# Local attention: first operands loaded during the stage that stores them, and key rows split evenly in chunks

## The chip, the core and the metric

One of the eight cores of one Trainium2 chip. The metric is the device time of one execution in microseconds (us). Each engine has its own instruction stream: TensorE (PE; its weight loads PEld), VectorE (DVE), ScalarE (ACT), GpSimd (POOL) and SyncE (SP), which issues most DMAs. They meet only at semaphores. "SPq" and "ACTq" in the profile are DMA issues of SP and ACT.

## What is computed

Four layers on an image of 2 x 64 x 64 tokens with 256 channels. Layers 0 and 2 are local attentions with 8 heads of 32 channels (7 x 7 and 3 x 3 neighbours), each with its MLP; layer 1 filters in the frequency domain; layer 3 is a global attention. Of layer 0, cut to what matters (layer 2 has the same form with K = 3 and an arsinh norm in place of the layer norm):

```python
B, H, W, C = 2, 64, 64, 256; NH, K, HD = 8, 7, 32
xn = _ln(x, ln1_w, ln1_b)
qkv = (xn @ qkv_w.T + qkv_b).reshape(B, H, W, 3, NH, HD)
q, k, v = ...
k_nb = k[:, :, ih, iw, :].reshape(B, NH, H, W, K * K, HD)
v_nb = v[:, :, ih, iw, :].reshape(B, NH, H, W, K * K, HD)
attn = softmax(einsum('bnijd,bnijkd->bnijk', q * HD ** -0.5, k_nb))
out = einsum('bnijk,bnijkd->bnijd', attn, v_nb)
x = shortcut + (out @ proj_w.T + proj_b)
```

## The kernel before

The program is a chain of `Phase` blocks. Each allocates its SBUF tiles and semaphores, runs one block of code per engine, clears its semaphores and ends in a barrier of all engines; tiles are freed at the end of their phase. For layers 0 and 2 the order is front stage (`f0`, `f2`), local attention (`l0`, `l2`), tail.

**Front stage** (`front_phase`, L117). 8192 tokens in 16 groups of 512. Per group: VectorE normalises x (`norm`, L386; x is in two buffers), TensorE transposes it (L283), ScalarE scales and splits it in a high and a low f16 part, TensorE multiplies with the weights, ScalarE and GpSimd split queries and keys into `f_qks` (L352, L353, L265), VectorE splits the values into `f_vs` (`split`, L427 to L445). VectorE's order is norm(g+1), split(g), norm(g+2), split(g+1). TensorE does the transposes of group g+1 between the q/k matmuls and the V matmuls of group g.

SP's queue in this stage is a loop (L235) that for each group g waits until x's buffer is free, loads x of group g+2 (L210), waits for the values of g and stores them (L221), then waits for and stores four blocks of queries and keys, 256 KB each (L227). At the end it waits for all stores. q and k go to `qk_local`, values with their low parts to `v_local` in DRAM.

**Local attention** (`local_attention_phase`, L851). Heads are taken one by one for each of the two images, 32 patches of 8 x 16 tokens per head, 512 steps in all. The keys of a patch are a window of `wr` x `wc` tokens: 14 x 22 for the 7 x 7 layer, 10 x 18 for the 3 x 3 layer. They lie in `NC` chunks of at most 128 partitions, cut by `window(k)` (L819): 5 + 5 + 4 rows (110, 110, 88 keys) and 7 + 3 rows (126, 54 keys). One step: scores = q.k plus the mask (L1004, L1008), row maximum (L1088), GpSimd scales it to the bias (L1124), exp (L1064), transposes by chunk (L1014), a high part (L1070) and a low part (L1093) of the probabilities, and two value matmuls per chunk (L1034, L1036). TensorE runs scores(s+3), transposes(s), values(s-2).

Loads: a head's queries and keys are 8 DMAs of 256 KB (`load_head`; two heads in SBUF). The values of 4 heads (a group) are gathered per patch and chunk by `load_window` (L931), 32 x NC DMAs a group; two groups in SBUF (`vwin`). At the start of the stage SP issues part of head 0, windows, the rest of head 0, windows, head 1, windows; ScalarE issues the identity (L1055), masks (L935) and the last chunk of each window, between its exps. From then on SP stores a head in two parts (L980), loads head n+2 and a quarter of the next group's windows (`load_part`).

Of the kernel before, what the change touches and what calls it, by code (L numbers as in the profile page):

```python
# [116 lines left out]
def front_phase(nc, name, kind, x, ident, w_qkv, b_qk, b_v, gamma, beta, qk_out, v_out, heads,  # L117
                q_patches, group_affine=None, xn_out=None):
# [12 lines left out]
    with Phase(nc, name) as ph:  # L131
# [6 lines left out]
        aux = ph.sb("aux", [P, TPG, C])  # L138
        root = ph.sb("root", [P, TPG, C])
# [5 lines left out]
        ab = [ph.sb(f"ab{u}", [P, 2, C]) for u in range(2)]  # L145
# [673 lines left out]
def window(k):  # L819

    wr, wc = PR + k - 1, PC + k - 1
    rows = P // wc
    return wr, wc, rows, -(-wr // rows)


def patch_origin(t, k):
# [24 lines left out]
def local_attention_phase(nc, name, qk, v, ident, masks, out, heads, k, scale):  # L851
# [31 lines left out]
    with Phase(nc, name) as ph:  # L883
        idt = ph.sb("ident", [P, P])
        idb = ph.sb("identb", [P, P], BF16)
        mask = ph.sb("mask", [P, 9, keys], BF16)
        q4 = [ph.sb(f"q{u}", [P, S], F16) for u in range(2)]
        k4 = [ph.sb(f"k{u}", [P, H, W], F16) for u in range(2)]
        vwin = [ph.sb(f"v{x}", [P, PATCHES * NC, HG * vw], F16) for x in range(NHG)]
# [36 lines left out]
        def load_window(eng, b, x, t, ch):  # L926

            img = v[b * S:(b + 1) * S, x * HG * vw:(x + 1) * HG * vw].rearrange("(r c) f -> r c f", c=W)
            _, _, r0, c0 = patch_origin(t, k)
            n, a = rows_of(ch), r0 + cr * ch  # L930
            eng.dma_start(vwin[x][0:n * wc, t * NC + ch, :],  # L931
                          img[a:a + n, c0:c0 + wc, :]).then_inc(v_loaded[x][t * PARTS // PATCHES], 16)

        def load_mask(eng, vr):
            eng.dma_start(mask[:, 3 * vr:3 * vr + 3, :],  # L935
                          masks[3 * vr:3 * vr + 3].rearrange("v p n -> p v n").bitcast(BF16)).then_inc(mask_in[vr], 16)

        @block.sync
        def _(sp):
            flat = lambda x: x[:, :, :].rearrange("p r c -> p (r c)")  # L940

            def load_head(n, u, first_q=0, last_q=S, first_k=0, last_k=S, done=None):
                done = done or head_loaded[u]
                b, h = n // heads % B, n % heads
                channels = slice(h * hd, (h + 1) * hd)
                for x in range(4):
                    sp.dma_start(q4[u][hd * x:hd * (x + 1), first_q:last_q],
                                 qk[0, channels, x % 2, b * S + first_q:b * S + last_q]).then_inc(done, 16)
                for x in range(4):
                    sp.dma_start(flat(k4[u])[hd * x:hd * (x + 1), first_k:last_k],  # L950
                                 qk[1, channels, x // 2, b * S + first_k:b * S + last_k]).then_inc(done, 16)

            def load_part(n):

                group, part = (n + 1) // HG + 1, (n + 1) % HG
                if group < B * NHG:
                    for t in range(part * PATCHES // HG, (part + 1) * PATCHES // HG):
                        for ch in range(NC):
                            load_window(sp, group // NHG, group % NHG, t, ch)


            def load_first(ts):
                for t in ts:
                    for ch in range(NC - 1):
                        load_window(sp, 0, 0, t, ch)

            load_head(0, 0, 0, EARLY_TOKENS, 0, EARLY_ROWS * W, first_loaded)
            load_first(range(4))
            load_head(0, 0, EARLY_TOKENS, S, EARLY_ROWS * W, S)
            load_first(range(4, PATCHES // 2))  # L970
            load_head(1, 1)
            load_first(range(PATCHES // 2, PATCHES))
            load_part(-1)
            for n in range(B * heads):
# [6 lines left out]
                if n + 2 < B * heads:  # L981
                    load_head(n + 2, u)
# [5 lines left out]
        def _(pe):  # L988
            pe.wait_ge(consts_in, 16)
            pe.wait_ge(consts, CONSTS)  # L990

            def scores(s):
# [13 lines left out]
                if s < PATCHES:  # L1006
                    pe.wait_ge(mask_in[vr], 16)
# [10 lines left out]
            def values(s):  # L1018
# [4 lines left out]
                if t % (PATCHES // PARTS) == 0:  # L1023
                    pe.wait_ge(v_loaded[x][t * PARTS // PATCHES], 16 * PATCHES * NC // PARTS * (b + 1))
# [28 lines left out]
        def _(act):  # L1053
            act.sem_inc(exp_done, SB)
            act.dma_start(idt[:, :], ident).then_inc(consts_in, 16)  # L1055
            for t in range(ASIDE):
                load_window(act, 0, 0, t, NC - 1)
                load_mask(act, t)
            act.wait_ge(consts_in, 16)
            act.activation(idb[:, :], idt[:, :], ACT.Copy).then_inc(consts, 1)  # L1060
            for s in range(STEPS + 4):
# [4 lines left out]
                if s + ASIDE < PATCHES:  # L1066
                    load_window(act, 0, 0, s + ASIDE, NC - 1)
# [1426 lines left out]
```

## Time and profile before

| | |
|---|---|
| median of 3 runs | 5363.19 us (5362.64 to 5372.07) |
| the profiled execution | 5376.24 us, of which 5374.4 us from its first to its last instruction |
| mean granted TensorE clock | 0.925 of full speed |
| busy: PE, DVE, ACT, POOL | 86%, 71%, 70%, 45% |
| stage f0 / l0 (us from the start) | 0 to 236 / 236 to 781 |
| stage f2 / l2 | 1650 to 1939 / 1939 to 2384 |

The busy shares are averages over some fifteen stages. The last third of the span is the global attention, which the change does not touch.

### The profile page before, as it was taken

The page shows a single profiled execution, that of the slowest core. Times are in us where ns is not written, and L with a number is a line of the kernel's source. Part 1 is how long each engine was busy: PE and PEld are TensorE (multiplying, and loading weights), DVE is VectorE, ACT ScalarE, POOL GpSimd, SP SyncE. Part 2 cuts the span into 40 slices and gives each one's busy share as a digit, 9 for nine tenths or more (in the row PEclk, how much of TensorE's full clock was granted, in tenths as well). Part 3 has the DMA queues.
Part 4 walks back from the last instruction along what each step waited for, and adds up shares of the span by engine and source line. Part 5 has one row for each costly group of instructions (what it writes and reads, how often), then busy time and mean ns, then how long its engine had stood idle before and what let it go on. Part 6 is the DMA issues. An engine that isn't in the chain of part 4 may idle for free. (4 is left out here: it accounts for less than half of the span.)

```text
span 5374.4 us, 137553 instructions
## 1 busy us (share of the span) xinstructions
PE 4638.2 (86%) x49113; PEld 3052.8 (57%) x49113; DVE 3835.8 (71%) x7312; ACT 3771.1 (70%) x5816; POOL 2433.4 (45%) x3042
## 2 busy tenths in 40 slices
PE   6679978996865669979957799999999999999997
PEld 3356656663532347766634366666666666656666
DVE  6579986663124549864436788888888888888883
ACT  5479974441215759877725499989989899989993
POOL 4323323330002323333317366666666666666664
PEclk9789989998777869989969799999999999999999
DMA  4456631116255346642237501010010101010105
GB/s 145 147 128 132 136 92 47 54 53 172 47 151 166 125 129 140 139 90 73 81 102 238 148 4 37 4 31 10 17 23 6 33 5 36 5 36 5 36 5 193
DMA packets 562329, 433.00 MB, mean 81 GB/s; under 512 B 226907, under 2 KB 542429, under 8 KB 550877
## 3 DMA queue, kind: packets, MB, share of 16 engines
q1 hardware_dynamic: 543549, 408.35, 29.5%
q10 hardware_dynamic: 18464, 20.40, 1.2%
q8 instruction: 203, 3.33, 0.3%
q14 instruction: 113, 0.93, 0.1%
HBM read 268.91 MB, written 159.74 MB: 80 GB/s over the span
## 5 line engine op out<-in xcount | busy, mean ns | idle before, releaser
L599 POOL TENSOR_TENSOR ga_p_lo<-ga_p,ga_p_hi 128x512 f16<-128x512 f32 x1281 | 1460.5, 1157 | 810.5 <-DVE ga_p_lo L760 756.5
L741 DVE TENSOR_REDUCE ga_part_max<-ga_mx 128x1 f32<-128x512 f32 x2096 | 1377.4, 685 | 177.1 <-PE ga_mx L615 166.0
L710 ACT ACTIVATE ga_p<-ga_st 128x1024 f32<-128x1024 f32 x1027 | 1051.9, 1024 | 251.7 <-PE ga_st L633 189.8
L713 ACT ACTIVATE ga_p_hi<-ga_st 128x1024 f16<-128x1024 f32 x1026 | 1044.7, 1018 | 1.3 <-issue 1.3
L615 PE MATMUL ga_mx<-ga_k_hh,ga_q_hl 128*128 128x512 f16 x2096 | 808.2, 386 | 70.7 <-DVE ga_part_max L741 43.5
L655 PE MATMUL ga_o_ps<-ga_v,ga_p_lo 128*128 128x65 f16 x8192 | 857.6, 192 | 8.8 <-issue 8.7
L653 PE MATMUL ga_o_ps<-ga_v,ga_p_hi 128*128 128x64 f16 x8192 | 862.2, 195 | 0.0
L651 PE MATMUL ga_o_ps<-ga_v,ga_p_hi 128*128 128x65 f16 x8192 | 860.2, 193 | 0.0
L651 PEld LDWEIGHTS ga_o_ps<-ga_v,ga_p_hi 128*128 128x128 f16 x8192 | 761.6, 96 | 105.1 <-issue 22.3
L653 PEld LDWEIGHTS ga_o_ps<-ga_v,ga_p_hi 128*128 128x128 f16 x8192 | 760.6, 97 | 54.3 <-issue 1.1
L631 PE MATMUL ga_st<-ga_q_hl,ga_k_hh 128*128 (+1 forms) x2054 | 780.8, 380 | 11.6 <-issue 10.2
L633 PE MATMUL ga_st<-ga_q_hm,ga_k_lc 128*128 (+1 forms) x2054 | 781.1, 380 | 4.1 <-issue 4.1
L655 PEld LDWEIGHTS ga_o_ps<-ga_v,ga_p_lo 128*128 128x128 f16 x8192 | 762.3, 99 | 0.0
L760 DVE TENSOR_TENSOR ga_p_lo<-ga_p,ga_p_hi 128x512 f16<-128x512 f32 x769 | 530.5, 690 | 82.1 <-POOL ga_p_lo L599 55.9
L1070 ACT ACTIVATE l_ph<-l_pt 110x384 f16<-110x384 f32 (+1 forms) x1024 | 449.5, 439 | 130.0 <-PE l_pt L1014 114.9
L1093 DVE TENSOR_TENSOR l_pl<-l_pt,l_ph 110x384 f16<-110x384 f32 (+1 forms) x1024 | 497.5, 486 | 57.9 <-ACT l_ph L1070 53.2
L1014 PE MATMUL l_pt<-l_ident,l_p 128*110 128x128 f32 (+3 forms) x2560 | 483.0, 288 | 27.3 <-DVE l_pl L1093 22.2
L615 PEld LDWEIGHTS ga_mx<-ga_k_hh,ga_q_hl 128*128 (+1 forms) x2096 | 203.1, 97 | 522.2 <-DVE ga_part_max L741 359.2
L1124 POOL TENSOR_SCALAR l_bias<-l_neg_max 128x1 f32<-128x1 f32 x1024 | 196.4, 192 | 669.7 <-DVE l_neg_max L1088 659.0
L1064 ACT ACTIVATE l_p<-l_sc,l_bias 128x308 f32<-128x308 f32 (+1 forms) x1024 | 476.3, 465 | 8.4 <-POOL l_bias L1124 8.2
L1088 DVE TENSOR_REDUCE l_neg_max<-l_sc 128x1 f32<-128x308 f32 (+1 forms) x1024 | 410.1, 401 | 67.4 <-PE l_sc L1008 67.3
L1034 PE MATMUL l_ov<-l_v,l_ph 110*128 110x65 f16 (+3 forms) x2560 | 341.6, 197 | 55.2 <-DMA l_v<-v_local 54.0
(236 smaller groups left out, 8668.8 us busy)
## 6 DMA issues: line engine op xcount, KB each, us to landing
qk_local<-f_qks SPq DMA_DIRECT2D x128, 256.0 KB, 2.8
l_q<-qk_local SPq DMA_DIRECT2D x120, 256.0 KB, 5.1
l_k<-qk_local SPq DMA_DIRECT2D x120, 256.0 KB, 8.0
v_local<-f_vs SPq DMA_DIRECT2D x32, 520.0 KB, 3.3
att_local<-l_o SPq DMA_DIRECT2D x64, 256.0 KB
t_a<-att_local SPq DMA_DIRECT2D x32, 512.0 KB
x<-t_y SPq DMA_DIRECT2D x128, 128.0 KB
f_x<-x SPq DMA_DIRECT2D x32, 512.0 KB, 4.0
```

The source lines that it names most:

```text
L599: pool.tensor_tensor(p_lo[kp % RING][:, h, :], p32[kp % RING][:, h, :], p_hi[kp % RING][:, h, :], ALU.subtract).then_inc(low_pool, 1)
L615: pe.matmul(mx[x][:, :], q_hl[u][:, bass.ds(q0 + tq * P, P)], k_hh[u][:, (2 * c + x) * 512:(2 * c + x + 1) * 512], start=True, stop=True). ...
L631: pe.matmul(st[kp % ST][:, h, :], k_hh[u][:, keys], q_hl[u][:, bass.ds(q0, GT)], start=True, stop=False)
L633: last = pe.matmul(st[kp % ST][:, h, :], k_lc[u][:, keys], q_hm[u][:, bass.ds(q0, GT)], start=False, stop=True)
L651: pe.matmul(o, hi, vt[u][:, kt, 0:hd + 1], start=(kt == 0 and tq == 0), stop=done, skip_group_check=True)
L653: pe.matmul(o[:, 0:hd], hi, vt[u][:, kt, hd + 1:vw], start=False, stop=done, skip_group_check=True)
L655: last = pe.matmul(o, lo, vt[u][:, kt, 0:hd + 1], start=False, stop=done, skip_group_check=True)
L710: act.activation(p32[kp % RING][:, :, :], st[kp % ST][:, :, :], ACT.Exp, scale=exp_scale)
L713: act.activation(p_hi[kp % RING][:, :, :], st[kp % ST][:, :, :], ACT.Exp, scale=exp_scale).then_inc(exp_done, 1)
L741: dve.tensor_reduce(part_max[:, k // KC, part:part + 1], mx[x][:, :], AX.X, ALU.max).then_inc(mx_read, 1)
L760: dve.tensor_tensor(p_lo[kp % RING][:, h, :], p32[kp % RING][:, h, :], p_hi[kp % RING][:, h, :], ALU.subtract).then_inc(low_dve, 1)
L1093: dve.tensor_tensor(p_lo[s % SB][0:ck, :], pt[s % 2][0:ck, 0:NC * P], p_hi[s % SB][0:ck, :], ALU.subtract).then_inc(lo_ready, 1)
```

## The change

1. A new class `LocalTiles` holds the identity, masks, two heads' queries and keys and the first value buffer of a local attention. Its tiles are allocated before the front stage and live until the local attention ends. The local phase takes them as `held`.
2. The front stage of layers 0 and 2 gets `ahead`: `given` (identity and the whole mask table, 0.7 MB in layer 0 and 0.4 MB in layer 2), issued on SP right after the weights, and `made` (heads 0 and 1 and group 0's windows of image 0, 16 + 96 DMAs in layer 0, 16 + 64 in layer 2). After the stores of group 8, the first of the second image, SP waits until all stores up to group 8 have landed; then it issues a seventh of `made` behind the stores of each of groups 8 to 14. At the stage's end it waits for all of them.
3. SP's loop over groups in the front stage is written out (all three front stages).
4. The local phase loses its own first loads, ScalarE's DMA issues and the waits for them.
5. `window(k)` splits the rows evenly: 5 + 5 rows (90, 90 keys) for the 3 x 3 layer, 5 + 5 + 4 as before for the 7 x 7 layer.

```diff
@@ front_phase
             for dst, src in loads:
                 sp.dma_start(dst, src).then_inc(vectors_in, 16)
             sp.dma_start(w[:, :, :], w_qkv.rearrange("(c p) n -> p c n", p=P)).then_inc(w_in, 16)
-            with sp.Fori(0, GROUPS // 2 - 1) as i:
-                for u in range(2):
+
+            given, made = ahead if ahead else ([], [])
+            BEGIN, END = GROUPS // B, GROUPS - 1
+            for dst, src in given:
+                sp.dma_start(dst, src).then_inc(ahead_in, 16)
+            for g in range(GROUPS):
+                u, i = g % 2, g // 2
+                if g + 2 < GROUPS:
                     sp.wait_ge(x_used[u], i + 1)
-                    load(2 * i + 2 + u, u)
-                    store(2 * i + u, u)
-            for u in range(2):
-                store(GROUPS - 2 + u, u)
+                    load(g + 2, u)
+                store(g, u)
+                if made and g == BEGIN:
+                    for w_ in range(2):
+                        stored = (g + 2 - w_) // 2
+                        sp.wait_ge(qk_stored[w_], 16 * QK_UNITS * stored + FREE)
+                        sp.wait_ge(v_stored[w_], 16 * stored + FREE)
+                if BEGIN <= g < END:
+                    n = len(made)
+                    for dst, src in made[(g - BEGIN) * n // (END - BEGIN):(g - BEGIN + 1) * n // (END - BEGIN)]:
+                        sp.dma_start(dst, src).then_inc(ahead_in, 16)
+            if ahead:
+                sp.wait_ge(ahead_in, 16 * (len(given) + len(made)))
@@ window
-    rows = P // wc
-    return wr, wc, rows, -(-wr // rows)
+    chunks = -(-wr // (P // wc))
+    return wr, wc, -(-wr // chunks), chunks
@@ class LocalTiles
+    def window_load(self, tile, b, x, t, ch):
+        S, HG, vw = H * W, self.HG, self.vw
+        _, wc, cr, _ = window(self.k)
+        img = self.v[b * S:(b + 1) * S, x * HG * vw:(x + 1) * HG * vw].rearrange("(r c) f -> r c f", c=W)
+        _, _, r0, c0 = patch_origin(t, self.k)
+        n, a = self.rows_of(ch), r0 + cr * ch
+        return tile[0:n * wc, t * self.NC + ch, :], img[a:a + n, c0:c0 + wc, :]
+
+    def made(self):
+        return (self.head_loads(0) + self.head_loads(1)
+                + [self.window_load(self.vwin0, 0, 0, t, ch) for t in range(PATCHES) for ch in range(self.NC)])
@@ local_attention_phase, SP
-            load_head(0, 0, 0, EARLY_TOKENS, 0, EARLY_ROWS * W, first_loaded)
-            load_first(range(4))
-            load_head(0, 0, EARLY_TOKENS, S, EARLY_ROWS * W, S)
-            load_first(range(4, PATCHES // 2))
-            load_head(1, 1)
-            load_first(range(PATCHES // 2, PATCHES))
             load_part(-1)
@@ local_attention_phase, PE
-            pe.wait_ge(consts_in, 16)
             pe.wait_ge(consts, CONSTS)
...
-                if s == 0:
-                    pe.wait_ge(first_loaded, 128)
-                elif s == EARLY_TOKENS // P or s > 0 and t == 0:
-                    pe.wait_ge(head_loaded[u], 128 * (pair + 1))
+
+                if t == 0 and pair > 0:
+                    pe.wait_ge(head_loaded[u], 128 * pair)
...
-                if s < PATCHES:
-                    pe.wait_ge(mask_in[vr], 16)
...
-                if t % (PATCHES // PARTS) == 0:
-                    pe.wait_ge(v_loaded[x][t * PARTS // PATCHES], 16 * PATCHES * NC // PARTS * (b + 1))
+                if t % (PATCHES // PARTS) == 0 and group > 0:
+                    pe.wait_ge(v_loaded[x][t * PARTS // PATCHES], 16 * PATCHES * NC // PARTS * (b + (x > 0)))
@@ local_attention_phase, ACT
-            act.dma_start(idt[:, :], ident).then_inc(consts_in, 16)
-            for t in range(ASIDE):
-                load_window(act, 0, 0, t, NC - 1)
-                load_mask(act, t)
-            act.wait_ge(consts_in, 16)
             act.activation(idb[:, :], idt[:, :], ACT.Copy).then_inc(consts, 1)
...
-                if s + ASIDE < PATCHES:
-                    load_window(act, 0, 0, s + ASIDE, NC - 1)
```

`head_loads(n)` gives the 8 DMAs of a head, as `load_head` did. Where the stage needs no `aux`, `root` or `ab` tile, it no longer allocates it.

How the queues read at two places. SP in f0, from the stores of group 8 to the stores of group 9 and the windows behind them, in the changed kernel (`f_x` is x of group 11, `f_vs` and `f_qks` the values, queries and keys to be stored, `l_q`, `l_k`, `l_v` the tiles of the local attention):

```order
L225 DMA v_local<-f_vs 128x4x520
L231 DMA qk_local<-f_qks 256x1x512 x4
L258 DMA l_q<-qk_local 32x4096 x4
L258 DMA l_k<-qk_local 32x4096 x4
L258 DMA l_q<-qk_local 32x4096 x4
L258 DMA l_k<-qk_local 32x4096 x4
L214 DMA f_x<-in_x 128x4x256
L225 DMA v_local<-f_vs 128x4x520
L231 DMA qk_local<-f_qks 256x1x512 x4
L258 DMA l_v<-v_local 110x1x260 x2
```

Before, the load of x followed the four stores of queries and keys with nothing between; now 16 DMAs stand there, and in the groups after it 16 windows.

ScalarE at the start of l0 before:

```order
L1055 DMA l_ident<-in_ident 128x128
L931 DMA l_v<-v_local 88x1x260
L935 DMA l_mask<-in_masks 128x3x308
L931 DMA l_v<-v_local 88x1x260
L935 DMA l_mask<-in_masks 128x3x308
L931 DMA l_v<-v_local 88x1x260
L935 DMA l_mask<-in_masks 128x3x308
L1060 ACTIVATE l_identb<-l_ident 128x128
L1064 ACT_TABLE_LOAD
L1064 ACTIVATE l_p<-l_sc,l_bias 128x308
```

and in the changed kernel:

```order
L1073 ACTIVATE l_identb<-l_ident 128x128
L1077 ACT_TABLE_LOAD
L1077 ACTIVATE l_p<-l_sc,l_bias 128x308 x2
L1081 ACTIVATE l_ph<-l_pt 110x384
L1077 ACTIVATE l_p<-l_sc,l_bias 128x308
```

The seven DMA issues ahead of the copy of the identity, and those between the exps, are gone.

## Rows read from the trace of the kernel before

**Rows 1.** Busy time by stretch (f0, f2): PE, PEld, DVE, ACT, POOL, PEclk, DMA share, GB/s

```profile
0.00:236.00 236.00, 163.43 (x896) 97.42 (x896) 139.67 (x306) 126.24 (x214) 113.88 (x103) 0.92 0.45 147
1650.00:1939.00 289.00, 176.27 (x896) 104.27 (x896) 162.09 (x162) 209.91 (x276) 113.46 (x99) 0.80 0.37 120
```

**Rows 2.** Waits from 236 to 320 us (total, times, longest); timeline at l0's, l2's start

```profile
PEld l_ov L1034 <- DMA l_v<-v_local: 35.2, 5, 14.0
...
236.08 0.41 ACTq L1055 DMA_DIRECT2D l_ident<-in_ident  x1
...
244.98 0.41 PE L1004 MATMUL l_sc<-l_k,l_q 128*128 128x308 f16 x1 [19.42 <-DMA l_k<-qk_local]
...
1939.21 0.38 ACTq L1055 DMA_DIRECT2D l_ident<-in_ident  x1
...
1947.03 0.31 PE L1004 MATMUL l_sc<-l_k,l_q 128*128 128x180 f16 x1 [18.39 <-DMA l_k<-qk_local]
```

**Rows 3.** Row maxima l_neg_max by stretch: DVE busy (count), POOL, PEclk, DMA share, GB/s

```profile
245.00:320.00 75.00, 15.65 (x34) 6.33 (x33) 0.65 0.49 116
320.00:740.00 420.00, 207.65 (x445) 85.14 (x444) 1.00 0.58 127
1947.00:2020.00 73.00, 18.67 (x56) 10.62 (x56) 0.66 0.61 137
2020.00:2250.00 230.00, 103.12 (x309) 59.26 (x310) 1.00 0.67 141
```

**Rows 4.** The same view, two stretches after a wait of TensorE

```profile
1980.00:2004.00 24.00, 6.05 (x19) 3.46 (x18) 0.50 0.37 91
268.00:276.00 8.00, 2.13 (x5) 0.77 (x4) 0.66 0.33 87
```

**Rows 5.** Timeline of SP's queue in f0: start, us of all together

```profile
193.64 0.39 SPq L221 DMA_DIRECT2D v_local<-f_vs  x1
194.37 3.25 SPq L227 DMA_DIRECT2D qk_local<-f_qks  x4
197.84 0.73 SPq L210 DMA_DIRECT2D f_x<-in_x  x1
...
220.76 0.40 SPq L221 DMA_DIRECT2D v_local<-f_vs  x1
...
228.80 3.02 SPq L227 DMA_DIRECT2D qk_local<-f_qks  x4
```

**Rows 6.** VectorE at a norm's start in f0; landing times; loads of x in f0

```profile
193.71 1.40 DVE L396 BATCH_NORM_STATS2 f_stats<-f_x 128x6 f32<-128x256 f32 x4 [0.25 <-DVE f_vs L445]
...
f_x<-in_x SPq DMA_DIRECT2D x16, 512.0 KB, 4.0
...
qk_local<-f_qks SPq DMA_DIRECT2D x128, 256.0 KB, 2.8
...
L210 SPq MOVE f_x<-in_x x14: 29/29/29, 14.3 to 197.8; - x14
```

**Rows 7.** Busy time while a head loads (as rows 1); SP's windows with and without that

```profile
337.00:351.00 14.00, 12.67 (x156) 9.18 (x155) 13.75 (x36) 12.47 (x32) 4.47 (x19) 1.00 0.89 189
...
251.57 10.57 SPq L931 DMA_DIRECT2D l_v<-v_local  x8
...
319.60 14.97 SPq L931 DMA_DIRECT2D l_v<-v_local  x20
```

**Rows 8.** Busy time while TensorE waits and only windows flow, as rows 1

```profile
296.00:304.00 8.00, 1.92 (x19) 1.58 (x20) 0.48 (x1) 0.30 (x1) 0.19 (x1) 0.50 0.33 88
```

**Rows 9.** SP's queue in f2; ns to issue a window in l2 (min/median/max)

```profile
1873.06 0.40 SPq L221 DMA_DIRECT2D v_local<-f_vs  x1
...
1923.83 0.40 SPq L221 DMA_DIRECT2D v_local<-f_vs  x1
...
1931.87 3.01 SPq L227 DMA_DIRECT2D qk_local<-f_qks  x4
...
L931 SPq DMA_DIRECT2D l_v<-v_local x32: 737/752/5203, 1966.3 to 1998.1; - x32
```

More of the change, by code:

```diff
@@ L117, in front_phase @@
 def front_phase(nc, name, kind, x, ident, w_qkv, b_qk, b_v, gamma, beta, qk_out, v_out, heads,
-                q_patches, group_affine=None, xn_out=None):
+                q_patches, group_affine=None, xn_out=None, ahead=None):
     hd = C // heads
@@ L137, in front_phase @@
         xn = [ph.sb(f"xn{u}", [P, TPG, C]) for u in range(2)]
-        aux = ph.sb("aux", [P, TPG, C])
-        root = ph.sb("root", [P, TPG, C])
+        if kind != "layer":
+            aux = ph.sb("aux", [P, TPG, C])
+        if kind == "arsinh":
+            root = ph.sb("root", [P, TPG, C])
         stats = ph.sb("stats", [P, TPG, 6])
@@ L144, in front_phase @@
         eps = ph.sb("eps", [P, 1])
-        ab = [ph.sb(f"ab{u}", [P, 2, C]) for u in range(2)]
+        if group_affine is not None:
+            ab = [ph.sb(f"ab{u}", [P, 2, C]) for u in range(2)]
         gcol = ph.sb("gamma", [P, CH])
@@ L189, in front_phase @@
         xn_stored = ph.sems("xn_stored", 2)
+        ahead_in = ph.sem("ahead_in")
         block = ph.block()
@@ L848, in neighbour_masks, with __init__, rows_of, head_loads @@
     return (out.reshape(9, P, wr * wc).view(np.uint32) >> 16).astype(np.uint16)
-def local_attention_phase(nc, name, qk, v, ident, masks, out, heads, k, scale):
+class LocalTiles:
+    HG = 4
+    def __init__(self, nc, stack, name, qk, v, ident, masks, heads, k):
+        self.qk, self.v, self.heads, self.k = qk, v, heads, k
+        self.hd = C // heads
+        self.vw = 2 * self.hd + 1
+        wr, wc, cr, self.NC = window(k)
+        self.groups = heads // self.HG
+        sb = lambda n, shape, dt=F32: stack.enter_context(nc.sbuf_tensor(f"{name}_{n}", shape, dt))
+        self.idt = sb("ident", [P, P])
+        self.mask = sb("mask", [P, 9, wr * wc], BF16)
+        self.q4 = [sb(f"q{u}", [P, H * W], F16) for u in range(2)]
+        self.k4 = [sb(f"k{u}", [P, H, W], F16) for u in range(2)]
+        self.vwin0 = sb("v0", [P, PATCHES * self.NC, self.HG * self.vw], F16)
+        self.given = [(self.idt[:, :], ident), (self.mask[:, :, :], masks.rearrange("v p n -> p v n").bitcast(BF16))]
+    def rows_of(self, ch):
+        wr, _, cr, _ = window(self.k)
+        return min(cr, wr - cr * ch)
+    def window_load(self, tile, b, x, t, ch):
[5 more added lines that the diff above has]
+        return tile[0:n * wc, t * self.NC + ch, :], img[a:a + n, c0:c0 + wc, :]
+    def head_loads(self, n):
+        S, hd, u = H * W, self.hd, n % 2
+        b, h = n // self.heads, n % self.heads
+        channels, toks = slice(h * hd, (h + 1) * hd), slice(b * S, (b + 1) * S)
+        keys = self.k4[u][:, :, :].rearrange("p r c -> p (r c)")
+        return ([(self.q4[u][hd * x:hd * (x + 1), :], self.qk[0, channels, x % 2, toks]) for x in range(4)]
+                + [(keys[hd * x:hd * (x + 1), :], self.qk[1, channels, x // 2, toks]) for x in range(4)])
+    def made(self):
+        return (self.head_loads(0) + self.head_loads(1)
+                + [self.window_load(self.vwin0, 0, 0, t, ch) for t in range(PATCHES) for ch in range(self.NC)])
+def local_attention_phase(nc, name, held, out, scale):
     S = H * W
+    heads, k = held.heads, held.k
     hd = C // heads
@@ L868, in local_attention_phase @@
     STEPS = B * heads // 2 * N
-    ASIDE = 3
-    EARLY_TOKENS = 2 * PR * W
-    EARLY_ROWS = min(H, 2 * PR + k // 2 + 1)
     TWO = 2
@@ L883, in local_attention_phase @@
     with Phase(nc, name) as ph:
-        idt = ph.sb("ident", [P, P])
+        idt, mask, q4, k4 = held.idt, held.mask, held.q4, held.k4
         idb = ph.sb("identb", [P, P], BF16)
[L886 to L889, printed above, removed]
+        vwin = [held.vwin0] + [ph.sb(f"v{x}", [P, PATCHES * NC, HG * vw], F16) for x in range(1, NHG)]
         o_head = [ph.sb(f"o{u}", [P, PATCHES, hd]) for u in range(2)]
@@ L901, in local_attention_phase @@
         ov = [ph.ps(f"ov{x}", [P, 512]) for x in range(2)]
-        consts_in = ph.sem("consts_in")
         consts = ph.sem("consts")
-        mask_in = ph.sems("mask_in", 3)
-        first_loaded = ph.sem("first_loaded")
         head_loaded = ph.sems("head_loaded", 2)
@@ L924, in local_attention_phase @@
         CONSTS = 1 + 2
[L926 to L936, printed above, removed]
         @block.sync
         def _(sp):
[L940 to L951, printed above, removed]
             def load_part(n):
@@ L956, in load_part @@
                 if group < B * NHG:
+                    x = group % NHG
                     for t in range(part * PATCHES // HG, (part + 1) * PATCHES // HG):
                         for ch in range(NC):
[L959 to L965, printed above, removed]
-            load_head(0, 0, 0, EARLY_TOKENS, 0, EARLY_ROWS * W, first_loaded)
-            load_first(range(4))
-            load_head(0, 0, EARLY_TOKENS, S, EARLY_ROWS * W, S)
-            load_first(range(4, PATCHES // 2))
-            load_head(1, 1)
-            load_first(range(PATCHES // 2, PATCHES))
+                            dst, src = held.window_load(vwin[x], group // NHG, x, t, ch)
+                            sp.dma_start(dst, src).then_inc(v_loaded[x][t * PARTS // PATCHES], 16)
             load_part(-1)
@@ L981, in _ @@
                 if n + 2 < B * heads:
-                    load_head(n + 2, u)
+                    for dst, src in held.head_loads(n + 2):
+                        sp.dma_start(dst, src).then_inc(head_loaded[u], 16)
                 load_part(n)
@@ L2418, in build @@
     x1 = scratch("x1", (T, C))
-    front_phase(nc, "f0", "layer", x0, ident, a["w_qkv0"], a["b_qk0"], a["b_v0"], a["g10"], a["be10"],
-                qk_l, v_l, NHL, True)
-    local_attention_phase(nc, "l0", qk_l, v_l, ident, a["masks7"], att_l, NHL, 7, HDL ** -0.5)
+    with ExitStack() as stack:
+        held = LocalTiles(nc, stack, "l0", qk_l, v_l, ident, a["masks7"], NHL, 7)
+        front_phase(nc, "f0", "layer", x0, ident, a["w_qkv0"], a["b_qk0"], a["b_v0"], a["g10"], a["be10"],
+                    qk_l, v_l, NHL, True, ahead=(held.given, held.made()))
+        local_attention_phase(nc, "l0", held, att_l, HDL ** -0.5)
     split_tail_phase(nc, "t0", "layer", att_l, x0, ident, a["w_proj0"], a["b_proj0"], x1, True,
@@ L2435, in build @@
     x3 = scratch("x3", (T, C))
-    front_phase(nc, "f2", "arsinh", x2, ident, a["w_qkv2"], a["b_qk2"], a["b_v2"], a["g12"], a["be12"],
-                qk_2, v_2, NHL, True)
-    local_attention_phase(nc, "l2", qk_2, v_2, ident, a["masks3"], att_2, NHL, 3, HDL ** -0.5)
+    with ExitStack() as stack:
+        held = LocalTiles(nc, stack, "l2", qk_2, v_2, ident, a["masks3"], NHL, 3)
+        front_phase(nc, "f2", "arsinh", x2, ident, a["w_qkv2"], a["b_qk2"], a["b_v2"], a["g12"], a["be12"],
+                    qk_2, v_2, NHL, True, ahead=(held.given, held.made()))
+        local_attention_phase(nc, "l2", held, att_2, HDL ** -0.5)
     tail_phase(nc, "t2", "arsinh", att_2, x2, ident, a["w_proj2"], a["b_proj2"], x3, True,
```

## The prediction

> **What bounds the kernel now.** The kernel is a chain of stages with a barrier between them, so a change is worth what it is worth inside its own stages: here the first and third front stage (f0, f2) and the local attentions behind them (l0, l2). I read in this order: busy time of the stages, waits at the start of l0, a count of steps, SP's queue in the front stage, then the durations of the DMAs that move.
>
> The front stages use the DMA engines for 0.45 and 0.37 of their time [rows 1]. So there is room, but not a free stage: x loads and stores are 2.1 MB per group of 512 tokens. At the start of l0 TensorE waits 35.2 us in five waits for value windows, and its first score starts at 245.0 though the stage's first instruction is at 236.1; in l2 it is 1947.0 against 1939.2 [rows 2]. The price of these waits is best taken from a count of steps, one row maximum per step. From 320 to 740 us l0 makes 445 in 420 us, 0.944 us each; from 245 to 320 it makes 34, which should take 32.1 us and takes 75: 42.9 us lost. In l2 a step is 230/309 = 0.744 us; 56 steps in 73 us should be 41.7: 31.3 us lost [rows 3].
>
> **Gain in the local stages.** Identity, masks, two heads' queries and keys and group 0's values are now in SBUF before the barrier, so the first score follows ScalarE's copy of the identity (0.3 us), some 0.5 us after the stage starts: 245.0 - 236.1 - 0.4 = 8.5 us in l0, 1947.0 - 1939.2 - 0.4 = 7.4 in l2. ScalarE's 36 DMA issues in each go too; they lay beside the same waits and are not counted again. The 42.9 and 31.3 us go nearly whole: what is late next is group 1's values, 128 steps away, and head 2, 64 steps away, whose DMAs are issued as in the steady part.
>
> Not whole, because TensorE idles across the barrier and starts at the lower of its two clocks. In l0 the granted clock between 268 and 276 us averages 0.66, so 5.4 us at 0.5 and the rest at 1 [rows 4]; at some 0.6 of the rate that is 2 us. In l2 24 us in a row were at 0.50 with 19 steps in them [rows 4]: 24 - 19 x 0.744 = 9.9 us. Bounds for each stage are 2 and 10 us; I take l0's own 2, and for l2, whose 24 us are one restart of several, the middle, 6. So l0 gains 8.5 + 42.9 - 2 = 49.4 us and l2 7.4 + 31.3 - 6 = 32.7.
>
> Even chunks touch only l2 (7+3 rows become 5+5; l0 stays 5+5+4). Count and moving columns of its matmuls stay, and the time of ScalarE and VectorE on 126 partitions x 256 goes by the 256: nothing.
>
> **Cost in the front stages.** Now the queue [rows 5]. VectorE does norm(g+2) right after split(g+1); the norm at 193.71 starts 0.25 us after the split before it ends [rows 6]. The loop norm, transposes, V matmuls, split is one group's period: (220.76 - 193.64)/2 = 13.56 us. SP issues a group's stores in the 4.2 us behind a split T, then x(g+3), which VectorE wants 13.56 us after T. x lands 4.4 us later (0.4 to issue, 4.0 to land [rows 6]), so 5 us were spare. In f0, 16 DMAs are now put between; each x load has them ahead of it on SP and in its queue.
>
> *Group 8.* SP first waits for its stores to land (last issue at 3.6, landing 2.8 to 2.9 [rows 6]): 6.5 after T. Then 16 loads of 256 KB, 4.2 MB. The steady part moves 189 GB/s at 0.89 of the engines during such loads [rows 7]: 22.2 us at that rate, 19.8 at full share; I take 21. A load has 1.4 us ahead of its bytes (4.0 less 0.52 MB at about 200 GB/s), and x(11), behind all of them, 2.6 us of its own: 6.5 + 1.4 + 21 + 2.6 = 31.5. Wanted at 13.6: **17.9 us lost**.
>
> *Groups 9 to 14*: 16 windows each. SP issues 20 windows in 14.97 us when nothing is in its way, 0.75 each, so 12 us [rows 7]. Times after group 8's T, each split being 13.56 after its norm can start:
> - x(12): after 31.5 the engines owe one group's traffic (0.45 x 13.56 = 6.1) and 16 windows. While only windows flow, 88 GB/s go [rows 8]; a window is 110 or 88 pieces of 520 bytes, 53 KB on average, so 0.61 us, 9.7 for 16. 31.5 + 15.8 = 47.3, wanted at T10 = 31.5 + 13.56 = 45.1: 2.2.
> - x(13): T10 + 4.2 + 12 + 4.4 = 65.7, wanted at T11 = 60.9: 4.8.
> - x(14): T11 + 20.6 = 81.5, wanted at T12 = 79.3: 2.2. x(15): T12 + 20.6 = 99.9, wanted at T13 = 95.1: 4.8.
> - T14 = 113.5 (81.4 before). Windows of group 14 stand ahead of the last group's stores: SP is done at T14 + 4.2 + 12 + 2.8 = 19.0 instead of 11.05: 8.0.
>
> f0 loses 17.9 + 2.2 + 4.8 + 2.2 + 4.8 + 8.0 = 39.9, say 40 us.
>
> *f2* has a longer period, (1923.83 - 1873.06)/3 = 16.92 us [rows 9], and 80 DMAs, 11 or 12 a group. Group 8: 6.3 + 1.4 + 11 x 1.31 + 2.6 = 24.7 against 16.92: 7.8. x(12) has 5 heads and 6 windows ahead: 24.7 + 6.3 + 6.6 + 3.7 = 41.3 against 41.6: nothing. Windows of 90 partitions are not in the trace; those of 126 take 0.752 us to issue [rows 9], 0.80 with the gap, and I take that (0.70 + gap for l0's 110 is the lower end). 12 windows are 9.6 us, so x(13) and x(15) land at 4.0 + 9.6 + 4.4 = 18.0, 1.1 late each; x(14), behind 11, is in time. The end: 4.0 + 9.6 + 2.7 = 16.3 against 11.1: 5.2. f2 loses 15.2 us.
>
> The two given loads at the start (0.8 MB) are behind the weights and ahead of x(2), which is not issued until 14.3 us [rows 6]: nothing. The unrolled SP loop: nothing in groups 0 to 7, where SP has its 5 us spare; without them it would be the loop's period.
>
> **Sum.** -49.4 + 40.0 - 32.7 + 15.2 = -26.9 us. The profiled execution took 5376.2, so 5349; the median of the runs is 13.0 lower, so **5336 us**.
>
> **A rule beside the rows.** While TensorE waits for windows, from 296 to 304 us, the DMA share is 0.33 and 88 GB/s flow [rows 8]; read alone, that says two thirds are free. The Trainium skill ("DMA: Bandwidth & Descriptors", section "Why a DMA increments its semaphore by 16 and not by 1") has it that a DMA runs on the largest number of engines up to 16 that divides the slowest dimension of both sides. For 5 rows of keys and 110 partitions that is 5 engines, 0.31 of 16: the trace agrees (0.33), those five are full, and the even chunks turn 7 and 3 engines into 5 and 5. By the free reading x(12) would land at 31.5 + 6.1 + 0.33 x 9.7 = 40.8 and lose nothing, a sum 2.2 us better; by the rule it loses the 2.2 counted above.
>
> **Rivals.**
> - *The loads do not hold x back* (chance 0.12): only issue time counts. x(11) then lands at 6.5 + 7.4 + 4.4 = 18.3, 4.7 late, and f2's in time: 13.2 + 7.8 = 21 us better, 5315. For it: share 0.45 in f0. Against: in l0, issues behind eight such loads stretch from 0.75 to 1.32 us [rows 7].
> - *The front eats the gain* (0.20): with stores on the engines a window takes 0.95 to 1.1 us to issue. From the next rival each 0.1 us costs about 10 us: 5356 to 5372, no change within 0.2%. For it: the front's stores use the same engines.
> - *Slower* (0.14): 8 windows took 10.57 us behind head loads, 1.32 each [rows 7]. If SP meets that all through, 16 windows take 21.1 us and SP itself sets the period. The same steps give f0 a loss of 78 and f2 of 35, 58 more: 5394. It is slower than before from 1.03 us per window, by over 0.2% from 1.13. Against: those 8 stood behind a head, and the front has gaps.
> - That the change does not do what it says could only be group 1 or head 2 being late; both keep their distance.
>
> **Numbers.** My forecast has 0.54, with a range of its own of 5322 to 5352 (8 us more clock loss, 0.15 us per window). A measurement tells about 0.2% (10.7 us) from no change. Faster by more: 0.12 + 0.52 = 0.64; within: 0.20 + 0.02 = 0.22; slower 0.14. The range 5308 to 5378 takes in the fast rival and the even case and leaves out the slow one.
>
> **What would show it.** Right: first score half a microsecond into l0 and l2, no wait of TensorE for values in the first 32 steps; in f0 one wait for x(11) of about 18 us, then about 2 and 5 in turn, f0 ending about 40 us and f2 15 us later; l0 about 49 and l2 33 us shorter. Wrong: a window's issue over 1 us, the x(11) wait under 5 us, or a clock of 0.5 well into l0.

## The result, and the profile after

The changed kernel takes 5311.7 us (median of 4 runs, 5309.4 to 5319.1) against 5364.2 (4 runs, 5362.6 to 5372.1): a ratio of 0.990, with a 95% interval of 0.9884 to 0.9916, 52.5 us less. The forecast was 5336, inside a range of 5308 to 5378; about half of the gain was foreseen. The profiled execution took 5309.4 us with a span of 5307.6, 66.8 below the span of the profiled execution before. The stages, whose bounds are the first instruction behind each barrier (by this rule l2 of the kernel before ends at 2377.8, not at the 2384 of its table of times):

| stage | before, us | after, us | difference | forecast |
|---|---|---|---|---|
| f0 | 0 to 236.0 | 0 to 278.9 | +42.9 | +40.0 |
| l0 | to 781.5 (545.5) | to 769.7 (490.8) | -54.7 | -49.4 |
| between, code not touched | to 1650.7 (869.2) | to 1627.2 (857.5) | -11.7 | 0 |
| f2 | to 1939.1 (288.5) | to 1926.2 (299.0) | +10.6 | +15.2 |
| l2 | to 2377.8 (438.7) | to 2308.5 (382.3) | -56.4 | -32.7 |
| rest | to 5374.4 | to 5307.6 | +2.5 | 0 |

The third line is scatter between executions: in the seven experiments below the same stages took 860.0 to 866.9 us, so this pair holds the longest and the shortest of the nine. It explains most of why the two profiled spans differ by 66.8 and the medians by 52.5, so a stage is read against several runs here.

**Start of the local stages.** Rows of the timeline of after, two at l0's start and one at l2's (start, duration, engine, line, operation, idle time before and what ended it):

```profile
278.99 0.31 ACT L1073 ACTIVATE l_identb<-l_ident 128x128 bf16<-128x128 f32 x1 [20.59 <-PEq L62]
279.57 0.44 PE L1024 MATMUL l_sc<-l_k,l_q 128*128 128x308 f16 x1 [19.86 <-DVE l_pt L1095]
...
1926.89 0.33 PE L1024 MATMUL l_sc<-l_k,l_q 128*128 128x180 f16 x1 [16.59 <-DVE l_pt L1095]
```

The first score comes 0.67 us behind the stage's start at 278.9 (9.0 before, [rows 2]), and in l2 0.7 (7.8 before). No wait for l_v is left among the waits from 279 to 320, where [rows 2] had 35.2 us. The same count as [rows 3], on after (busy VectorE, then POOL, clock, DMA share, GB/s):

```profile
279.00:322.00 43.00, 21.14 (x45) 8.37 (x44) 0.93 0.27 60
322.00:740.00 418.00, 208.72 (x445) 84.81 (x446) 1.00 0.56 122
...
2206.00:2286.00 80.00, 37.12 (x113) 21.31 (x112) 1.00 0.56 110
```

In l0, 45 steps take 43 us, 0.96 each, where the steady part takes 418/445 = 0.939: the steady rate holds from the start. The last row holds the surprise. A steady step of l2 takes 80/113 = 0.708 us, and it took 0.744 [rows 3].

**The clock.** Busy time by stretch of after (PE, PEld, DVE, ACT, POOL, granted clock, DMA share, GB/s):

```profile
278.00:282.00 4.00, 2.38 (x9) 1.16 (x10) 1.89 (x6) 2.31 (x4) 0.38 (x2) 0.50 0.08 22
282.00:286.00 4.00, 4.00 (x32) 3.25 (x32) 2.69 (x7) 3.03 (x8) 0.76 (x4) 0.66 0.29 75
286.00:290.00 4.00, 3.76 (x47) 2.60 (x46) 4.00 (x12) 3.91 (x11) 0.94 (x5) 1.00 0.28 74
...
1930.00:1934.00 4.00, 4.00 (x38) 3.28 (x36) 3.11 (x10) 3.12 (x11) 0.76 (x4) 0.58 0.23 65
1934.00:1938.00 4.00, 3.52 (x48) 2.50 (x45) 3.83 (x15) 3.92 (x14) 1.37 (x7) 1.00 0.25 70
```

Both stages start at 0.50 (1.2 GHz) behind TensorE's idle 20 and 17 us, and are at 1.00 (2.4 GHz) after 7 to 8 us. Each loses some 2 to 3 us by it: in l0 the forecast was 2, in l2 it was 6.

**The front stage.** SP's queue of after in f0 (start, us of all together), which answers to [rows 5]:

```profile
143.99 3.00 SPq L231 DMA_DIRECT2D qk_local<-f_qks  x4
...
156.87 0.42 SPq L214 DMA_DIRECT2D f_x<-in_x  x1
...
157.96 10.04 SPq L231 DMA_DIRECT2D qk_local<-f_qks  x4
168.05 14.67 SPq L258 DMA_DIRECT2D l_v<-v_local  x16
182.77 0.47 SPq L214 DMA_DIRECT2D f_x<-in_x  x1
...
254.73 0.38 SPq L225 DMA_DIRECT2D v_local<-f_vs  x1
255.24 3.68 SPq L231 DMA_DIRECT2D qk_local<-f_qks  x4
258.96 11.38 SPq L258 DMA_DIRECT2D l_v<-v_local  x16
270.39 0.47 SPq L225 DMA_DIRECT2D v_local<-f_vs  x1
270.98 3.07 SPq L231 DMA_DIRECT2D qk_local<-f_qks  x4
```

VectorE's norms of the same kernel in f0, which answer to [rows 6] (in brackets its idle time before, and what ended it):

```profile
172.12 1.41 DVE L415 BATCH_NORM_STATS2 f_stats<-f_x 128x6 f32<-128x256 f32 x4 [15.13 <-DMA f_x<-in_x]
187.22 1.41 DVE L415 BATCH_NORM_STATS2 f_stats<-f_x 128x6 f32<-128x256 f32 x4 [1.45 <-DMA f_x<-in_x]
206.67 1.41 DVE L415 BATCH_NORM_STATS2 f_stats<-f_x 128x6 f32<-128x256 f32 x4 [5.86 <-DMA f_x<-in_x]
222.37 1.40 DVE L415 BATCH_NORM_STATS2 f_stats<-f_x 128x6 f32<-128x256 f32 x4 [2.04 <-DMA f_x<-in_x]
241.10 1.41 DVE L415 BATCH_NORM_STATS2 f_stats<-f_x 128x6 f32<-128x256 f32 x4 [5.53 <-DMA f_x<-in_x]
```

The waits are 15.1, 1.5, 5.9, 2.0 and 5.5, in all 30.0 us; forecast were 17.9, 2.2, 4.8, 2.2, 4.8, in all 31.9, with the same rhythm. 16 windows take 11.4 us behind the stores; the 14.67 is the first batch, issued behind the heads, whose last load goes out at 156.4. The four stores ahead of it are stretched in the same way, from 3.0 to 10.04 us; from 150 to 174 us the DMA share is 1.01. From the stores of group 14 (254.73), the last but one, to the last store issued (274.05) SP takes 19.3 us, against 11.06 in [rows 5]: 8.3 more, forecast 8.0. In f2, SP's queue of after, from the stores of group 9:

```profile
1815.63 0.38 SPq L225 DMA_DIRECT2D v_local<-f_vs  x1
...
1838.03 0.37 SPq L225 DMA_DIRECT2D v_local<-f_vs  x1
...
1905.49 0.38 SPq L225 DMA_DIRECT2D v_local<-f_vs  x1
...
1909.04 8.77 SPq L258 DMA_DIRECT2D l_v<-v_local  x12
...
1918.44 3.16 SPq L231 DMA_DIRECT2D qk_local<-f_qks  x4
```

A window of 90 partitions takes 8.77/12 = 0.73 us to issue, where I had 0.80. The period between the stores of groups 9 and 10 is 22.4 us, 5.5 over the usual 16.9 (forecast 7.8); at the end SP is busy 16.1 us from the stores of group 14 at 1905.49, 5.0 over the 11.1 of before (forecast 5.2). Between them the periods stay at 15.9 to 17.6.

### The profile page after: what moved, and what is told of

Its sections match the earlier page's. It is cut to its first block and busy times, and to the rows that moved or that the text cites. A ratio compares the mean times of both kernels' runs of the same rounds, so it can differ in the third digit from the quotient of the medians.

```text
span 5307.6 us, 136730 instructions
## 1 busy us (share of the span) xinstructions
PE 4553.6 (86%) x49113; PEld 2974.9 (56%) x49113; DVE 3816.8 (72%) x7312; ACT 3757.8 (71%) x5816; POOL 2427.9 (46%) x3042
## 5 line engine op out<-in xcount | busy, mean ns | idle before, releaser
L1032 PE MATMUL l_pt<-l_ident,l_p 128*110 128x128 f32 (+2 forms) x2560 | 467.0, 281 | 67.9 <-DVE l_pl L1104 46.3
L284 POOL TENSOR_TENSOR f_qks<-f_lin,f_qks 128x512 f16<-128x512 f32 x192 | 250.3, 1312 | 313.1 <-ACT f_qks L372 310.6
```

## The experiments

**1, 2 and 3: which edit gives what.** The theories differ in what gives the time that l2 gained beyond the forecast: the chunks, or the loads. The chunks were forecast at nothing, yet l2 gained 24 us more than the forecast. e1 is the kernel before with the new chunks alone, e2 the changed kernel with the old chunks; e3 is the kernel before with SP's loop over the groups written out.

```diff
# e1; e2 is the reverse, in the changed kernel
-    rows = P // wc
-    return wr, wc, rows, -(-wr // rows)
+    chunks = -(-wr // (P // wc))
+    return wr, wc, -(-wr // chunks), chunks
# e3
-            with sp.Fori(0, GROUPS // 2 - 1) as i:
-                for u in range(2):
...
+            for g in range(GROUPS):
+                u, i = g % 2, g // 2
```

> The kernel before with even chunks alone (5 + 5 rows of keys in l2 in place of 7 + 3; nothing is moved). Theory A: chunks of two sizes make TensorE lose time at each change of the number of weight rows. In l2 it was busy 229 of 230 us before and 199 of 230 after, so it was the bound there; alone this gives the step 0.735 instead of 0.744 us (4.6 us over 512 steps) and a shorter step while the clock is at 0.50 (1.26 us before), together 5 to 15 us: 5349 to 5359. Rival B, the prediction's term: even chunks cost and give nothing, 5364, and l2's extra 24 us come from the ended waits alone.

> The changed kernel with the old chunks (7 + 3 rows in l2). Theory A: l2 goes from 382 us back towards 390 to 406, since the step is 0.744 us and TensorE at the low clock stays there longer; total 5320 to 5336. Rival B: 5312, no change.

> The kernel before with SP's loop over groups written out in the front stages, nothing else. The prediction put this at nothing: 5364. Rival: the longer periods of groups 0 to 7 of f0 in the changed kernel (13.8 us against 12.3 to 12.8 in five of them before, some 5 us in all) come from the written-out loop; then f0 is 241 us long and the total 5369, and TensorE's clock in f0 is lower from the start.

Measured: e1 5350.0 us (10 runs) against 5365.5, ratio 0.997 (0.996 to 0.998), 15.5 less; its l2 takes 417.7 us instead of 438.7. e2 5330.0 us, ratio 0.9937 (0.9921 to 0.9954); its l2 takes 402.2 us and its l0 490.4. e3 5368.2 us (10 runs), ratio 1.0009 (0.9997 to 1.0022); its f0 takes 239.5 us, and its l2, with the code of before, 432.4.

So the chunks give 15.5 us alone, 18.3 beside the loads (5330.0 less 5311.7), and the loads made ahead give 34.2 (5364.2 less 5330.0): within 3 us the parts add up to the 52.5. The medians are the measure here, since l2 of one and the same code took 438.7 us in one execution and 432.4 in another. e3's f0 comes out as its rival had it, 3.5 us longer and at a lower clock, but not by the loop: e1, with the old loop, has an f0 of 240.3, and e6 below, with the new one, 237.0. The loop is worth nothing that can be measured. Why the chunks count is seen where l2 is steady. Busy time by stretch (columns as above), the kernel before:

```profile
2090.00:2240.00 150.00, 149.45 (x1615) 119.05 (x1613) 141.46 (x504) 143.69 (x454) 59.14 (x253) 1.00 0.67 142
```

e2:

```profile
2104.00:2184.00 80.00, 80.00 (x866) 63.73 (x864) 75.80 (x270) 76.90 (x245) 31.34 (x135) 1.00 0.68 143
```

And the kernel after:

```profile
2206.00:2286.00 80.00, 70.78 (x899) 52.03 (x898) 75.49 (x282) 77.64 (x255) 32.48 (x140) 1.00 0.56 110
```

Before, TensorE is the bound: busy for 149.45 of 150 us. In e2 it is 80.00 of 80 for 108 steps, 0.741 us a step; in after 70.78 for 113 steps, 0.626. The matmuls are as many, 8 a step. With the even chunks TensorE has 9 us to spare, and ScalarE, at 77.64 of 80, is the next bound at 0.708 a step. The step falls by 0.033 us, for 512 steps 17 us, between the 15.5 and 18.3 that were measured. Where TensorE's time goes is seen in its weight loads, which here start one behind the other. Five loads of one step of e2 (start, duration, line, operation):

```profile
2149.93 0.10 PEld L1052 LDWEIGHTS l_ov<-l_v,l_ph 126*128 126x128 f16 x1
2150.04 0.10 PEld L1054 LDWEIGHTS l_ov<-l_v,l_pl 126*128 126x128 f16 x1
2150.18 0.09 PEld L1052 LDWEIGHTS l_ov<-l_v,l_ph 54*128 54x128 f16 x1
2150.19 0.10 PEld L1054 LDWEIGHTS l_ov<-l_v,l_pl 54*128 54x128 f16 x1
2150.33 0.10 PEld L1024 LDWEIGHTS l_sc<-l_k,l_q 128*128 128x128 f16 x1
```

From 126 to 54 rows the next load starts 0.14 us later, from 54 to 54 0.01, and from 54 to 128 rows 0.14 again. It is no single case: of 81 steps of e2 read from 2104 to 2164 us, every one has both changes at 0.13 to 0.14. With 90 and 90 rows (after) the same five loads start at 2240.50, .61, .64, .67 and .70. From the first to the score's it is 0.40 us in e2 and 0.20 in after.

**4: is it the small chunk, or any change of size?** e7 is the changed kernel with 6 and 4 rows of keys in l2, 108 and 72 partitions.

```diff
-    return wr, wc, -(-wr // chunks), chunks
+    return wr, wc, 6 if k == 3 else -(-wr // chunks), chunks
```

> The changed kernel with 6 + 4 rows of keys in l2 (108 and 72 partitions) in place of 5 + 5 (90 and 90). It asks what made 7 + 3 (126 and 54) slow. Theory A: a matmul on 64 partitions or fewer uses TensorE in another way, and each change between the two loses about 0.1 us, twice a step; 72 is over 64, so l2 stays at 382 us and the total at 5312. Rival B: any change of the number of rows costs: l2 402 us, 5330, as with 7 + 3.

Measured: 5314.8 us (5314.1 to 5316.1), ratio 0.9904 (0.9882 to 0.9926); l2 takes 384 us. Weight loads of e7 in a step:

```profile
2250.82 0.10 PEld L1054 LDWEIGHTS l_ov<-l_v,l_pl 108*128 108x128 f16 x1
2250.85 0.10 PEld L1052 LDWEIGHTS l_ov<-l_v,l_ph 72*128 72x128 f16 x1
2250.88 0.10 PEld L1054 LDWEIGHTS l_ov<-l_v,l_pl 72*128 72x128 f16 x1
2250.91 0.10 PEld L1024 LDWEIGHTS l_sc<-l_k,l_q 128*128 128x128 f16 x1
```

A change from 108 to 72 rows costs 0.03 us, as none at all does; from 2206 to 2286 us TensorE is busy 68.92 of 80 us, for 109 steps 0.632 each. So evenness is not what counts. A chunk of 54 rows among larger ones costs, one of 72 does not; where between the two the cost begins was not tried.

**5: what holds f0 back?** e4 is the changed kernel with x(g+3) issued right behind the stores of group g, ahead of the 16 loads, instead of behind them.

```diff
-                if g + 2 < GROUPS:
+                if g + 2 < GROUPS and not (made and g > BEGIN):
...
+                if made and BEGIN <= g < GROUPS - 3:
+                    sp.wait_ge(x_used[1 - u], (g + 1) // 2 + 1)
+                    load(g + 3, 1 - u)
```

> The changed kernel with x of group g+3 issued right after the stores of group g, ahead of the loads for the local attention, from group 8 on. Theory A (queue order): x no longer waits for SP's 11.5 us of window issues nor behind the heads' 4.2 MB; the waits of VectorE for x (15.1, 1.5, 5.9, 2.0 and 5.5 us in f0) are gone. SP itself is then the bound with 15.5 us a group; f0 is some 11 us shorter and f2 8: 5293. Rival B (bandwidth): the DMA engines are what is short, x only changes places, and the gain is under 5 us.

Measured: 5295.6 us (5294.0 to 5304.6), ratio 0.9872 (0.9856 to 0.9889), 16 less than the changed kernel. f0 takes 268.1 us, 10.8 less than in the changed kernel; but 4.5 of these lie ahead of group 8, where the two have the same code (see f0's cost below). From the stores of group 8 to the end of the stage it is 129.1 us against 135.4, 6.3 less, and f2 takes 295.8 against 299.0. VectorE still waits 13.3 us for x, in four waits, where theory A had none. SP's queue of e4:

```profile
195.05 0.47 SPq L225 DMA_DIRECT2D v_local<-f_vs  x1
...
199.68 11.55 SPq L261 DMA_DIRECT2D l_v<-v_local  x16
211.27 0.47 SPq L225 DMA_DIRECT2D v_local<-f_vs  x1
```

Now the stores of the next group follow straight behind the windows, 195.05 and 211.27: SP itself has become the loop's bound at 16.2 us a group, 11.6 of it windows. That is the mechanism of the slower rival, at 0.72 us a window, not 1.32. Both theories hold in part: the order counts, and behind it SP's own time. The two stages account for 9.5 of the 16 us by which the medians differ; the rest is not located.

**6: are heads or windows the costly part?** e6 is the changed kernel with identity, masks and the two heads ahead; group 0's windows are loaded at the start of the local stage, with waits of TensorE on them.

```diff
-        return (self.head_loads(0) + self.head_loads(1)
-                + [self.window_load(self.vwin0, 0, 0, t, ch) for t in range(PATCHES) for ch in range(self.NC)])
+        return self.head_loads(0) + self.head_loads(1)
...
+            for t in range(PATCHES):
+                for ch in range(NC):
+                    dst, src = held.window_load(vwin[0], 0, 0, t, ch)
+                    sp.dma_start(dst, src).then_inc(v_loaded[0][t * PARTS // PATCHES], 16)
```

> The changed kernel with identity, masks and the two heads loaded ahead, but group 0's values loaded at the start of the local stage by SP. Theory A: the values are the larger part. 96 windows at 0.745 us take 72 us against 31 us of steps that use them, so l0 grows by about 42 us, l2 by 64 x 0.72 = 46 against 23, 24 us; the front stages get back the windows' part, some 24 us in f0 and 1 in f2: 5353, near the kernel before. Rival B: the heads and the early first score carry the gain, values would arrive in time: 5290 to 5300.

Measured: 5329.3 us (5327.2 to 5337.9), ratio 0.993 (0.9908 to 0.9952), between the two theories. The local stages went as theory A had it: l0 531 us, 40 longer than in the changed kernel, and l2 411, 29 longer. A wait and SP's queue of e6 at l0's start:

```profile
PEld l_ov L1055 <- DMA l_v<-v_local: 31.8, 8, 6.6
...
237.22 68.38 SPq L996 DMA_DIRECT2D l_v<-v_local  x96
```

But f0 takes 237 us, with no wait of VectorE for x at all, where only the windows' 24 us were expected back and the wait for x(11) would have stayed. The reason is in the code that spreads the list: with only 16 items in it two or three fall to each group. SP's queue of e6:

```profile
144.73 0.82 SPq L258 DMA_DIRECT2D l_q<-qk_local  x2
```

So the 4.2 MB of the heads cost nothing in f0 when they are spread, and the 15.1 us come of 16 of them standing together in one group. Whether the windows too cost only by their placing, the next run asks.

**7: a version from these.** e5 is the changed kernel with x ahead as in e4, the windows spread over groups 2 to 13 instead of 9 to 14, and the heads over 8 to 13. The waits on the stores of the two groups before go with them.

```diff
-            BEGIN, END = GROUPS // B, GROUPS - 1
+            BEGIN, START_W, LAST = GROUPS // B, 2, GROUPS - 2
...
+                if made and START_W <= g < LAST:
+                    for w_ in (g - 2, g - 1):
+                        sp.wait_ge(v_stored[w_ % 2], 16 * (w_ // 2 + 1) + FREE)
...
+                    now = share(wins, g - START_W, LAST - START_W)
+                    if g >= BEGIN:
+                        now = share(heads_, g - BEGIN, LAST - BEGIN) + now
```

> The changed kernel with the same loads in another order: the windows spread over groups 2 to 13 (8 a group in layer 0, 5 or 6 in layer 2), the 16 head loads over groups 8 to 13, each as soon as the groups it reads have landed, and x of group g+3 ahead of them. Theory A: SP's 3.5 us of stores, 0.5 of x, 5.9 of windows and 1.2 of heads fit into f0's period of 13.56 us, so the loads cost the front stages nothing: f0 back to 236 to 240 us (279 in the changed kernel), f2 to 289 (299), total 5258 to 5266. Rival B: the DMA engines or the longer queue still hold x or the stores back: over 5275.

Measured: 5263.4 us (5261.3 to 5274.6, 5 runs) against 5368.6, ratio 0.9811 (0.9791 to 0.9831), the best of all. f0 takes 240.0 us and f2 290.3, near the 236.0 and 288.5 of before (e1, with the code of before, has an f0 of 240.3); from the stores of group 8 to the end of f0 it is 97.2 us against 98.0; l0 takes 490.8 and l2 383.5, as in the changed kernel. SP's queue of e5 in one period:

```profile
142.92 0.38 SPq L225 DMA_DIRECT2D v_local<-f_vs  x1
143.43 2.98 SPq L231 DMA_DIRECT2D qk_local<-f_qks  x4
146.46 0.71 SPq L214 DMA_DIRECT2D f_x<-in_x  x1
147.35 1.10 SPq L265 DMA_DIRECT2D l_q<-qk_local  x2
148.49 6.20 SPq L265 DMA_DIRECT2D l_v<-v_local  x8
156.43 0.39 SPq L225 DMA_DIRECT2D v_local<-f_vs  x1
```

x goes out 3.5 us after the split and SP is done at 154.7, 1.7 us before the next; VectorE has no wait for x in the whole stage. With the work spread, the whole of the loads made ahead is hidden, and the cost in f0 was a matter of their placing. It is near the edge: in groups 12 and 13 the eight windows take up to 8.2 us, and SP goes straight on to the next stores.

## Why the prediction was right, and where it missed

The mechanism of the main part was right: the waits at the start of the local stages went away, and the loads held x back in the front stages, in the rhythm that was forecast. But the loads by themselves gave 34.2 us where the sum had 26.9, and 18.3 came from a term put at nothing. That 5311.7 lies inside 5308 to 5378 is in part luck: the range reached so far down for the rival in which the loads do not hold x back, and the forecast's own range, 5322 to 5352, missed. The time alone, near that rival's 5315, would have spoken for it; the stages rule it out.

- **The term that was wrong: "Even chunks touch only l2 ... nothing."** It compared the count of matmuls, their moving columns, and ScalarE and VectorE by their free size. It left out what bounds a step of l2, TensorE busy for 149.45 of 150 us, and that its weight loads could cost by rows. The chunks give 15.5 us alone and 18.3 together with the rest (e1, e2): between 0.64 and 0.75 of the 24.3 us by which the median came out under the forecast.
- **Gain of l0, -49.4.** Measured -54.7 in the profiled pair, and 490 to 491 us in after, e2 and e5. The mechanism is right: the first score at once, no wait for values, the steady rate from the start. The term was 5 us too small. 2 of them are the steady step, 0.939 against 0.944 over 445 steps; for the other 3 no run here has a reason.
- **Gain of l2's waits, -32.7.** Two pairs give it by itself: 438.7 - 402.2 = 36.5 with the old chunks (before, e2) and 417.7 - 382.3 = 35.4 with the new ones (e1, after). The low clock, priced at 6 us, cost 2 to 3 at the start of l2 in after. A long stretch of it did come back in e2, but in the middle of the stage, and the kernel before has one there too. One row of TensorE's timeline of e2, the busy time of the stretch behind it, and the row maxima of such a stretch in the kernel before, behind a pause of 1.89 us at 2260.72 (busy VectorE, POOL, clock, DMA share, GB/s):

```profile
2063.76 0.44 PE L1032 MATMUL l_pt<-l_ident,l_p 128*126 128x128 f32 x2 [1.79 <-issue]
```

```profile
2064.00:2084.00 20.00, 20.00 (x150) 15.52 (x148) 13.22 (x44) 13.11 (x41) 4.84 (x21) 0.52 0.41 86
```

```profile
2264.00:2284.00 20.00, 6.01 (x18) 3.30 (x18) 0.50 0.50 103
```

  In e2 TensorE had stood still for 1.8 us and then ran 20 us at 0.52, busy all the time: 18 steps where 27 fit. So the 24 us of [rows 4] were no size to take for a restart behind a barrier, and such a stretch can follow a pause that no wait for values makes. It does not always: e3, with the same l2 as before, has 23 steps in the 20 us around its pause, and its l2 is 6.3 us shorter. In the six traces with even or 6 + 4 chunks, read in stretches of 8 us, the granted clock behind such pauses in the middle of l2 is never below 0.65. Whether the chunks are the reason, no run shows.
- **Cost of f0, +40.** Measured +42.9, of which 30.0 are the waits for x (31.9 forecast) and 8.3 SP's end (8.0). The first wait was 2.8 us shorter than forecast. But 5.5 of the 42.9 lie ahead of the stores of group 8, where no head or window is loaded yet, and they are scatter: this stretch has two rhythms, and the same code shows either. From the stores of group 0 to those of group 8 it is 103.8 to 104.4 us in before, e2, e4 and e6 (five of the eight periods at 12.3 to 12.8), and 109.1 to 110.5 in e1, e3, e5, e7 and after (13.4 to 14.4). e1's f0 has the code of before, e2's and e6's first groups that of after, so neither the loop nor the loads are the cause. TensorE's granted clock goes with it, before and then e1 from 40 to 140 us (busy time, columns as above):

```profile
40.00:140.00 100.00, 77.20 (x443) 44.99 (x441) 67.31 (x147) 57.32 (x98) 54.84 (x47) 0.95 0.48 156
```

```profile
40.00:140.00 100.00, 77.07 (x415) 48.60 (x414) 61.41 (x136) 56.21 (x96) 52.15 (x46) 0.87 0.46 151
```

  Which comes first, the clock or the rhythm, no run shows. From the stores of group 8 to the end of the stage it is 135.4 us in after and 98.0 before. These 37.4 us are what the loads cost in f0, and 40 was forecast.
- **Cost of f2, +15.2.** Measured +10.6. The x(11) wait came to 5.7 instead of 7.8, one later wait to 0.9 instead of two of 1.1, since a window of 90 partitions takes 0.73 us to issue and not 0.80, and the end took 5.0.
- **The rule of 5 engines.** [Rows 8] had a DMA share of 0.33 where only windows flow. e6 has such a stretch again, from 260 to 300 us: share 0.29, 76 GB/s. The Trainium skill ("DMA: Bandwidth & Descriptors", section "Why a DMA increments its semaphore by 16 and not by 1") gives 5 of 16, 0.31, for a window of 5 rows and 110 partitions. Both rows lie near it; no run here sets it apart from other reasons for such a share. x(12)'s wait, for which the free reading had none, came to 1.5 us, with 2.2 forecast.
- **The rivals.** "The loads do not hold x back" is out: x(11) waited 15.1 us. "The front eats the gain" needs 0.95 us a window and more, and the "slower" one 1.03; in after they take 0.71 to 0.73. Only the first batch, behind the heads, took 0.92.

## What to carry over

Before costing a change of tile sizes at nothing, look at which engine bounds a step there; if it is TensorE, compare how its weight loads follow one another for each size of the rows, not only their number and columns. When loads are moved ahead into another stage, it is their placing that costs: put the load that the loop waits for ahead of them, give each pass few enough that the queue's engine is done before the next pass, and start early; here that turned 52 us of gain into 105. And measure the parts of a combined edit each by itself, since the part taken for nothing may be a third of the gain. Where one stage of two profiles is compared, see first what the same stage takes in other executions of the same code: here 6 us of f0 and of l2 came and went that way.

## What was not expected of the hardware

- Weight loads of 54 rows between ones of 126 and 128: the next load starts 0.14 us later at each change, in all of 81 steps, against 0.03 between 108, 72 and 128 rows, or 90 and 90. TensorE's busy time per step goes from 0.626 to 0.741 us with as many matmuls.
- The issue of a DMA stretches behind much that is still to be moved: four stores took 10.04 us to issue behind 16 loads of 256 KB, and 3.0 us otherwise.
- TensorE's granted clock was 0.52 (near the level of 1.2 GHz) for 20 us in e2, some 140 us into l2, behind a pause of 1.8 us and with the engine busy all through. The kernel before has the like from 2264 us. Why it stayed there so long, no run shows.
- The same code of f0's first groups ran in either of two rhythms, 104 or 110 us for eight groups, at a granted clock of 0.95 or 0.87 from 40 to 140 us.
